# Group 2's input spectra moved from group 0's steps into the prologue

### Which function is being tuned?

```python
x = x + xattn(layernorm(x), ctx)      # rfft of q and k, irfft of their product, softmax over the
                                      # 9 largest lags, values turned by each lag and summed, @ Wo + bo
h = layernorm(x)
q, k, v = (fff(h, tree) for tree in "qkv")   # each row is routed to 1 of 16 leaves: relu(h @ w1 + b1) @ w2 + b2
x = x + softmax(q @ k.T / sqrt(128)) @ v
```

### What does the change do?

Group 2's x gets a transfer of its own, ahead of the output bias; VectorE measures it right after group 1's; GpSimd norms it ahead of the weights' splits; TensorE makes its spectra between the turn of group 0's lag weights and their spectrum, with 7 products of zeros ahead of them where there were 10; ScalarE copies them after group 2's context spectra. The steps of group 0 lose all of this.

```diff
             load_ctx(1)
+            sp.dma_start(x_of(2), group_rows(x, 2)).then_inc(x_in[2], 16)
             sp.dma_start(bo_all[:], bo.partition_broadcast(P)).then_inc(bo_in, 16)
...
-            sp.dma_start(x_all[:, 2:].rearrange("p g b n -> p (g b) n"),
-                         x[2 * G:].rearrange("b t d -> t b d")).then_inc(x_in[2], 16)
+            sp.dma_start(x_of(3), group_rows(x, 3)).then_inc(x_in[3], 16)
...
             add_output_bias(1)
+            norm_x(2)
 
             pool.wait_ge(sel_both_done, 1)
...
-            norm_x(2)
             for g in range(GROUPS):
...
-                        if s == at["x"]:
+                        if s == at["x"] and i > 2:
                             x_spectra(i, turn[1])
...
-            idle_products(10, hid_ps[0])
+            idle_products(7, hid_ps[0])
             turn_lag_weights(0)
+            x_spectra(2, hid_ps[2])
             lag_spectra(0)
...
             def take_x_spectra(j, src):
                 act.wait_ge(x_spec_ps, j + 1)
+                if j > 0:
+
+                    act.wait_ge(q_ps, j)
                 copy(x_spec[:], by_seq(src)).then_inc(x_spec_done, 1)
...
-                        if s == at["x"]:
+                        if s == at["x"] and i > 2:
                             take_x_spectra(i, turn[1])
...
             take_ctx_spectra(2, hid_ps[0])
+            take_x_spectra(2, hid_ps[2])
             open_gates()
...
             def measure_x(j):
-                dve.wait_ge(x_in[min(j, 2)], 16)
+                dve.wait_ge(x_in[j], 16)
+                if j > 0:
+                    dve.wait_ge(stats_done, j)
...
             measure_x(1)
+            measure_x(2)
             corr_product(0)
...
             agg_product(0)
-            measure_x(2)
             scale_agg(0, summed)
```

More of the change, by code:

```diff
@@ L259, in build @@
         gated_done, gated_relu_done, gated_lo_done = sem("gated_done"), sem("gated_relu_done"), sem("gated_lo_done")
-        x_in = [sem(f"x_in{i}") for i in range(3)]
+        x_in = [sem(f"x_in{i}") for i in range(GROUPS)]
         ctx_in = [sem(f"ctx_in{i}") for i in range(GROUPS)]
@@ L394, in add_output_bias @@
                 pool.wait_ge(bo_in, 16)
-                pool.wait_ge(x_in[min(j, 2)], 16)
+                pool.wait_ge(x_in[j], 16)
                 if j > 1:
@@ L494, in x_spectra @@
             def x_spectra(i, dst):
-                if i == 2:
-                    pe.wait_ge(prod_done, 6)
-                elif i > 2:
+                if i > 2:
                     pe.wait_ge(out_done, G * (i - 2))
```

### What does the profiler show before the change?

One profiled execution on the slowest core, in us unless ns is written; L12 is line 12 of the kernel. 1 busy time (PEld: TensorE's weight loads), 2 busy tenths in 40 slices (PEclk: granted clock), 3 DMA queues, 4 the chain that ended last, 5 costly groups with the idle time before them and its releaser, 6 DMA issues.

```text
span 232.5 us, 3556 instructions
## 1 busy us (share of the span) xinstructions
PE 215.7 (93%) x1109; PEld 174.3 (75%) x1113; DVE 157.6 (68%) x406; ACT 141.9 (61%) x284; POOL 138.1 (59%) x131
## 2 busy tenths in 40 slices
PE   7779877999999979999999989999989999999983
PEld 6678775887888757778887667878857878888862
DVE  2739877797669974777599777585796536555522
ACT  3425653575644566776464697385638675888861
POOL 4291716587656457965655576087547722989850
PEclk9999999999999999999999999999999999999999
DMA  6999000019210000775300000962100029630001
GB/s 192 342 289 314 3 0 0 20 37 223 59 48 1 0 0 3 154 147 124 93 0 0 0 3 18 222 165 74 39 0 0 0 73 213 143 92 0 3 0 45
DMA packets 19171, 18.24 MB, mean 78 GB/s; under 512 B 1360, under 2 KB 18032, under 8 KB 19152
## 3 DMA queue, kind: packets, MB, share of 16 engines
q1 hardware_dynamic: 18960, 17.83, 30.6%
q10 hardware_dynamic: 192, 0.18, 0.3%
HBM read 16.56 MB, written 1.44 MB: 77 GB/s over the span
## 4 chain that ended last, share of the span: by engine, by line
PE 66%; DVE 18%; ACT 8%; issue 6%; DVEq 1%; POOL 0%; another core or an unknown queue 0%; POOLq 0%
PE hid_ps L617 7%; PE hid_ps L618 7%; PE hid_ps L616 7%; PE mlp_ps L646 7%; PE mlp_ps L652 6%; PE mlp_ps L647 6%; DVE gated L1117 4%; PE turn_ps L536 3%; ACT w_raw L853 2%; PE turn_ps L537 2%; ACT masked_hi L831 2%; PE mlp_ps L481 2%; PE hid_ps L625 2%; PE turn_ps L682 2%; PE turn_ps L508 2%
## 5 line engine op out<-in xcount | busy, mean ns | idle before, releaser
L458 POOL TENSOR_TENSOR masked_lo<-gated,masked_hi 128x512 fp32r<-128x512 f32 x76 | 97.4, 1292 | 61.2 <-ACT gated L837 60.0
L831 ACT ACTIVATE masked_hi<-gated 128x512 fp32r<-128x512 f32 x76 | 47.9, 630 | 52.5 <-DVE gated L1117 52.4
L1117 DVE SCALAR_TENSOR_TENSOR gated<-hid_ps,b_col,w_raw 128x512 f32<-128x512 f32 x76 | 56.2, 748 | 29.6 <-PE hid_ps L618 25.1
L837 ACT ACTIVATE gated<-gated 128x512 f32<-128x512 f32 x76 | 47.0, 618 | 0.0
L646 PE MATMUL mlp_ps<-masked_hi,w_hi 128*128 128x512 f32 x96 | 41.0, 427 | 0.0
L616 PE MATMUL hid_ps<-x_hi,w_hi 128*128 128x512 f32 x96 | 38.9, 405 | 0.0
L652 PE MATMUL mlp_ps<-masked_lo,w_hi 128*128 128x512 f32 x96 | 38.0, 396 | 0.0
L617 PE MATMUL hid_ps<-x_lo,w_hi 128*128 128x512 f32 x96 | 38.0, 396 | 0.0
L618 PE MATMUL hid_ps<-x_hi,w_lo 128*128 128x512 f32 x96 | 37.8, 394 | 0.0
L647 PE MATMUL mlp_ps<-masked_hi,w_lo 128*128 128x512 f32 x96 | 37.8, 394 | 0.0
L433 POOL TENSOR_TENSOR w_lo<-w_raw,w_hi 128x1024 fp32r<-128x1024 f32 x6 | 14.2, 2382 | 16.0 <-DVE sel_both L1244 6.6
(11 more groups left out here) (143 smaller groups left out, 323.9 us busy)
## 6 DMA issues: line engine op xcount, KB each, us to landing
w_raw<-leaf_rows_dram SPq DMA_DIRECT2D x38, 256.0 KB, 4.4
w_raw<-w_dram SPq DMA_DIRECT2D x6, 512.0 KB, 8.0
ctx_sb<-ctx_dram SPq DMA_DIRECT2D x4, 256.0 KB, 5.7
out_dram<-x_all SPq DMA_DIRECT2D x3, 256.0 KB, 2.3
x_all<-x_dram SPq DMA_DIRECT2D x2, 256.0 KB, 4.4
x_all<-x_dram SPq DMA_DIRECT2D x1, 512.0 KB, 9.3
sel_raw<-sel_rows_dram SPq DMA_DIRECT2D x1, 432.0 KB, 9.6
leaf_rows_dram<-sel_raw SPq DMA_DIRECT2D x4, 96.0 KB, 1.8
```

What stands on the lines that cost most here:

```text
L458: nc.gpsimd.tensor_tensor(masked_lo[:, s % BUFFERS], gated[n % GATED_BUFFERS][:], masked_hi[:, s % BUFFERS].bitcast(F32), ALU.subtract).th ...
L831: nc.scalar.activation(masked_hi[:, s % BUFFERS], source, ACT.Relu).then_inc(masked_hi_done, 1)
L837: nc.scalar.activation(buf, buf, ACT.Relu).then_inc(gated_relu_done, 1)
L1117: nc.vector.scalar_tensor_tensor(gated[n % GATED_BUFFERS][:], hid_ps[s % HID_BANKS][:], b1_col[:, s:s + 1], masks[load % MASK_BUFFERS][:, ...
```

### What were the times without the change?

| what | value |
|---|---|
| time, median of 3 | 234.58 us (234.12 to 234.61) |
| the profiled execution's own time, its span | 234.28 us, 232.5 us |
| busy: TensorE, VectorE, ScalarE, GpSimd | 215.7, 157.6, 141.9, 138.1 us |
| TensorE's granted clock | 1.0 of full speed, all through |
| TensorE busy, each 5 us from 45 to 80 us | 5.00 us |
| DMA in 5 to 10 us | 323 GB/s, engines' mean busy share 1.05 |
| the output bias's transfer, issue to landing | issued at 3.80 us, 5.7 us |
| VectorE idle before group 0's first correlation product | 2.42 us, ended by TensorE |

### What happened to the run time?

Run time went up by 0.62%.

The changed kernel took 236.66 us, the median of 22 runs (234.59 to 239.04 us), beside 234.52 us of the kernel before (22 runs, 234.04 to 235.40 us). The ratio is 1.0062, 95% interval 1.0042 to 1.0083: slower, by 0.6%. (The ratio leaves out 4 runs of the changed kernel that lie over 1.5% above its fastest; median over median is 1.0091.)

What follows compares the result with a forecast made beforehand. The prediction took a dependence chain to bound the prologue and TensorE, busy 5.00 of every 5 us, group 0's steps. It summed 234.6 + 1.1 - 0.9 = 234.8 us, range 233.8 to 235.6.

Steps and rivals of the forecast that it cites:

- the steps of group 0 lose the spectra's 0.9 us: In group 0's steps: eight passes of group 2's spectra, 0.89 us, leave the chain, so VectorE's following stretch comes 0.89 us sooner.
- three products of zeros are worth little: In the prologue: dropping about 0.8 us of zeros buys at most 0.2 us, since TensorE then waited for the lag weights anyway.
- the bias's transfer lands about 0.8 us later, and GpSimd's work with it,: In the prologue: 256 KB queued ahead take about 0.8 us at 323 GB/s, moving everything behind on GpSimd by it.
- GpSimd's norm of group 2 takes as long as that of group 1, 5.9 us with its statistics,: In the prologue: starting at 18.04 us after the second bias sum, the norm would end near 23.9 us.
- the lag spectrum comes about 1.1 us late and "the dependences behind it pass that on": In the prologue: 0.35 us from the norm and about 0.8 us from the bias delay the lag spectrum and its dependences.
- The sum: Whole kernel: 234.6 us plus 1.1 us lost in the prologue minus 0.9 us gained in the steps, giving 234.8 us.

### Why was the prediction wrong?

The forecast was 234.8 us, little change; the kernel took 236.66 us, outside the range of 233.8 to 235.6 us.

The main cause: TensorE makes group 2's spectra ahead of group 0's lag spectrum, and so waits there for GpSimd's norm of group 2. In 12 of 22 runs its mean granted clock is lower besides; in three traces of such runs, of this kernel and of two variants with the same order, the clock fell to half in or right behind that wait, and stayed low while the prologue's chain ran through TensorE. With the same transfer, measuring, norm and spectra, but the spectra made and copied behind the aggregate, the kernel took 233.90 us beside 234.37 us of the kernel before (ratio 0.9969), and no run had a clock under 0.997.

Step by step:

- **That the steps of group 0 lose the spectra's 0.9 us** was right. From the first step's products to the correlation behind the spectra's old place it took 27.07 us before and 26.17 us after.
- **That three products of zeros are worth little** was right. The kernel before with seven instead of ten took 234.69 us, ratio 0.9998.
- **That the bias's transfer lands about 0.8 us later, and GpSimd's work with it,** was right in size: GpSimd's first bias sum started at 10.45 us instead of 9.67 us. That the 256 KB ahead of it are the reason is not shown: the transfer was also issued 0.55 us later, and the start differs between runs, 9.67 and 10.14 us in two traces with the old order of transfers. With the bias's transfer put ahead of group 2's x the kernel took 235.48 us.
- **That GpSimd's norm of group 2 takes as long as that of group 1, 5.9 us with its statistics,** was a term sized too small. It held in the traced run of 234.60 us (5.97 us from the bias sum's end), and not in the traced run of 238.04 us: 7.1 us (19.01 to 26.12 us), because two of its slices, one per sequence, took 1.29 and 1.54 us instead of 0.79 us while VectorE ran an instruction with two inputs in SBUF. With the longer of the two VectorE instructions moved away, all four slices took 0.80 or 0.81 us. Group 1's norm gave no hint of it, since the VectorE products beside it read one input from PSUM and its slices took 0.79 us.
- **That the lag spectrum comes about 1.1 us late and "the dependences behind it pass that on"** is the step that failed. The lateness was 1.33 us in the run of 234.60 us and 2.93 us in the run of 238.04 us (26.77 us against 23.84 us), and the wait was not merely passed on. In that long run the granted clock fell from 1.00 to 0.50 within a wait of 1.04 us and stayed there for about 7 us (about 3.4 us in the two other traces of a fall), and the way from the lag spectrum to the aggregate took 5.28 us. It took 3.41 us before, and 3.31 us in a run of the changed kernel with ten products of zeros, which had the same wait and the full clock. The sum priced TensorE's wait by its length and left out what the wait does to the clock.

The sum fits six of the 22 runs, at 234.59 to 234.77 us, and that partly by luck. In the traced one of them TensorE's start was itself late, as it is in some runs of the kernel before, so that against such a run the wait cost it only 0.53 us; and GpSimd's slices happened to start outside VectorE's two instructions, or close to their ends. Four runs that kept their clock took 235.52 to 236.15 us; a trace at 235.57 us and the full clock, of the variant with ten products of zeros, has the long slices and the lag spectrum 2.32 us late. The other twelve, with mean clocks of 0.985 to 0.993, took 237.65 us in the median. For the traced long run (span 236.2 us against 232.5 us) the terms are 2.93 us of lateness, 1.87 us of slower products behind it, and 0.90 us given back: 3.9 us, where 3.7 us were measured.

What stays open is why only about half of the runs lose the clock. In three traces it fell between 24.9 and 26.0 us, in or right behind TensorE's waits for the norm. In these three the turn of the lag weights started at 22.34 to 22.59 us, and in four traces at the full clock with the spectra at the same place at 23.00 to 23.40 us; whether the earlier start brings the fall was not tried. Filling those waits with products of zeros kept the clock in four runs of four (at 236.32 us, since the norm still ended late and the zeros delayed the spectra), but three such products at one place did not in six runs of ten, and a run with the same 1.04 us of idle time kept its clock. That the idle time is the trigger is therefore supported, and only the effect of the wait's place is shown. The Trainium skill ("TensorE: Matmul & The Clock Gate", Part 1: The HAM clock gate) says that the clock follows how busy TensorE has lately been, watched by a monitor that runs freely and is not reset when a kernel starts. The falls behind idle time agree with the first; no run here shows the phase of such a monitor.

### What carries over to other kernels?

Work that is moved into a gap of an engine that executes in order must have its input ready when the gap opens; otherwise the work behind it inherits the wait. When the engine is TensorE, ask also whether the new wait can cost its clock, and look at several runs with their granted clocks, since one trace may show only the runs that kept it. Before GpSimd is put on a path, look for VectorE instructions with two SBUF inputs beside it.

### What did the runs show of the hardware?

GpSimd's slices of the norm, 0.79 us alone, took 1.29 and 1.54 us when they started during a VectorE instruction that reads two tensors from SBUF, and ended 0.66 to 0.68 us behind it. The Trainium skill ("SBUF — State Buffer", SBUF: two separate sides) describes a port pair that VectorE and GpSimd lock for a whole instruction, taken by a VectorE operation with two SBUF inputs against a GpSimd one that reads SBUF. GpSimd's delays agree with that. By the same section of the Trainium skill whichever starts first holds the other off; that other direction does not show here, and the measurement decides: VectorE's 96x1152 instruction that started 0.20 us into a GpSimd slice took 1.45 us, and 1.41 us with GpSimd idle in the kernel before.

The granted clock took only the two levels 1.00 and 0.50 for any length of time; the means of 0.985 to 0.993 are a few microseconds at the lower one within 235 us (about 3.4 us in two traces with a mean of 0.991, about 7 us in one with 0.986).
